# Three of a head's 64 row gathers as single-row transfers with byte offsets from registers

## The diff under test

Slots 29, 30 and 31 (tile 1, k = 13 to 15) are now fetched row by row, in twelve shares of 32 rows. SyncE has seven shares, ScalarE five: two between the diagonals of tile 3, one after them, two between the diagonals of the next head's tile 0. GpSimd issues five gathers in that ring where it issued seven. VectorE multiplies the three row numbers by 1024 before it transposes them, and the source of a transfer is a byte range of the flat table at an offset straight from a register.

```diff
...
 GROUP = 8
 GROUPS = TOPK // GROUP
 RING = NT * GROUPS
-SPT, SPK = 1, TOPK - 1
-SP_RING = GROUPS * SPT + SPK // GROUP
-SP_ROWS = 16 * P
+FAR_T, FAR_K, FAR = 1, TOPK - 3, 3
+FAR_SLOT = TOPK * FAR_T + FAR_K
+FAR_RING = FAR_SLOT // GROUP
+FAR_ROWS = 16 * P
+ROW_BYTES = 4 * 2 * D
+SP_SHARE = [(0, 0), (0, 32), (0, 64), (0, 96), (1, 0), (1, 32), (1, 64)]
+ACT_IN_LAST, ACT_ALONE, ACT_IN_FIRST = [(1, 96), (2, 0)], [(2, 32)], [(2, 64), (2, 96)]
+ACT_SHARE = ACT_IN_LAST + ACT_ALONE + ACT_IN_FIRST
 HEADS = B * NH
 HX = D + 2
 
...
         pick = sb("pick", [P, TOPK, NC])
         row_f = sb("row_f", [P, TOPK])
         row_i = sb("row_i", [P, 2, NT, TOPK], U32)
-        sp_index = sb("sp_index", [P, 2, 2 * TOPK], U32)
+        far_row = sb("far_row", [P, 32], U32)
+        far_at = sb("far_at", [P, 2, 32], U32)
         wexp = sb("wexp", [P, 2, NT, TOPK])
         wsum = sb("wsum", [P, 2, NT])
         wrec = sb("wrec", [P, NT])
...
         prec = sb("prec", [P, NT])
 
 
+        rows_bytes = rows[:, :, :].bitcast(U8)
+        table_bytes = table.bitcast(U8).rearrange("r c -> (r c)")
         wpkT_sb = rows[0:DK, 0:8, :].rearrange("p a b -> p (a b)")
         keysT_sb = rows[0:DK, 8:16, :].rearrange("p a b -> p (a b)")
         wgT_sb = [rows[:, 16 + g, 0:D] for g in range(2)]
...
         @block.sync
         def _(sp):
             sp.sem_inc(y_out, 1)
-            sp.sem_inc(sp_row_in, 1)
-            sp.sem_inc(sp_index_used, 3)
+            for i in range(FAR):
+                sp.sem_inc(far_row_in[i], 1)
+            sp.sem_inc(sp_far_at_used, 3)
+            sp.sem_inc(act_far_at_used, 3)
             sp.dma_start(xb[:, :, :], x_v[:, 0:NT, :]).then_inc(x_in, 16)
             for dst, src in graph_loads:
                 sp.dma_start(dst, src).then_inc(graph_weights_in, 16)
...
                 sp.sem_inc(turn_sp, 1)
                 sp.dma_start(out_v[:, ds(NT * b, NT), :], yb[:, :, :]).then_inc(y_out, 16)
 
-            def fetch_rows(H, par, quarters):
-
-                for q in quarters:
-                    if q == 0:
-                        sp.wait_ge(sp_index_ready, H + 1)
+            def fetch_rows(H, par, share):
+
+                for i, p0 in share:
+                    if (i, p0) == SP_SHARE[0]:
+                        sp.wait_ge(far_at_ready, H + 1)
                         sp.sem_inc(turn_sp, 1)
-                        sp.wait_ge(kv_group, GROUPS * (NT * H + SPT) + SPK // GROUP + 1)
+                        sp.wait_ge(kv_group, GROUPS * (NT * H + FAR_T) + FAR_K // GROUP + 1)
                         sp.sem_inc(turn_sp, 1)
-                    at = 32 * q + TOPK * SPT + SPK
-                    _, index = nc.values_load_multi_w_load_instructions(
-                        sp_index[at:at + 1, par, :], engines=[mybir.EngineType.SP], min_val=0,
-                        max_val=NH * NKV - 1,
+                    _, at = nc.values_load_multi_w_load_instructions(
+                        far_at[p0 + i:p0 + i + 1, par, :], engines=[mybir.EngineType.SP], min_val=0,
+                        max_val=(NH * NKV - 1) * ROW_BYTES,
                         skip_runtime_bounds_check_because="a row number is a head's offset plus two key numbers under 128")
-                    if q == 3:
-                        sp.sem_inc(sp_index_used, 1)
+                    if (i, p0) == SP_SHARE[-1]:
+                        sp.sem_inc(sp_far_at_used, 1)
                     for r in range(32):
-                        p = 32 * q + r
-                        sp.dma_start(rows[p:p + 1, TOPK * SPT + SPK, :], table[ds(index[r], 1), :])\
-                            .then_inc(sp_row_in, 16)
+                        sp.dma_start(rows_bytes[p0 + r:p0 + r + 1, FAR_SLOT + i, :],
+                                     table_bytes[ds(at[r], ROW_BYTES)].unsqueeze(0)).then_inc(far_row_in[i], 16)
 
             with sp.Fori(0, B - 1) as b:
                 load_adj(b + 1)
                 load_x(b + 1)
                 for h in range(NH):
-                    fetch_rows(NH * b + h + 1, (h + 1) % 2, (0, 1, 2))
+                    fetch_rows(NH * b + h + 1, (h + 1) % 2, SP_SHARE[:-1])
                     if h == NH - 1:
                         store_y(b)
-                    fetch_rows(NH * b + h + 1, (h + 1) % 2, (3,))
+                    fetch_rows(NH * b + h + 1, (h + 1) % 2, SP_SHARE[-1:])
             for h in range(NH - 1):
-                fetch_rows(NH * (B - 1) + h + 1, (h + 1) % 2, (0, 1, 2, 3))
+                fetch_rows(NH * (B - 1) + h + 1, (h + 1) % 2, SP_SHARE)
             for t in range(NT):
                 sp.wait_ge(y_used, B * NH + t + 1)
                 sp.dma_start(out_v[:, NT * (B - 1) + t, :], yb[:, t, :]).then_inc(y_out, 16)
...
 
                         pool.wait_ge(kv_group, GROUPS * (NT * H + t) + g + 1)
                         pool.sem_inc(turn_pool, 1)
-                        for k in range(GROUP - 1 if ring == SP_RING and not all_rows else GROUP):
+                        for k in range(GROUP - FAR if ring == FAR_RING and not all_rows else GROUP):
                             pool.indirect_dma_start(
                                 rows[:, GROUP * ring + k, :], None, table,
                                 bass.IndirectOffsetOnAxis(
...
                     if k % GROUP == 0:
                         pe.wait_ge(diag_ready, GROUPS * n + k // GROUP + 1)
                         ring = slot // GROUP
-                        if ring == SP_RING:
-                            pe.wait_ge(row_in[ring], 16 * (GROUP - 1) * (H + 1) + 16)
+                        if ring == FAR_RING:
+                            pe.wait_ge(row_in[ring], 16 * (GROUP - FAR) * (H + 1) + 16 * FAR)
                         else:
                             pe.wait_ge(row_in[ring], 16 * GROUP * (H + 1))
-                    if slot == TOPK * SPT + SPK:
-                        pe.wait_ge(sp_row_in, SP_ROWS * H + 1)
+                    if FAR_SLOT <= slot < FAR_SLOT + FAR:
+                        pe.wait_ge(far_row_in[slot - FAR_SLOT], FAR_ROWS * H + 1)
                     last = mm(kv_ps[:, 0:2 * D], diag[:, t % 2, k, :], rows[:, slot, :],
                               start=(k == 0), stop=(k == TOPK - 1))
                     if k % GROUP == GROUP - 1:
...
                 A(wexp[:, par, t, :], best[:, par, t, :], ACT.Exp, bias=nbest[:, par, t:t + 1],
                   accum_out=wsum[:, par, t:t + 1]).then_inc(wexp_ready, 1)
 
-            def diagonals(H, par, t):
+            def load_at(H, par, share):
+
+                i, p0 = share
+                if share == ACT_SHARE[0]:
+                    act.wait_ge(far_at_ready, H + 1)
+                    act.sem_inc(turn_act, 1)
+                    act.wait_ge(kv_group, GROUPS * (NT * H + FAR_T) + FAR_K // GROUP + 1)
+                    act.sem_inc(turn_act, 1)
+                _, at = nc.values_load_multi_w_load_instructions(
+                    far_at[p0 + i:p0 + i + 1, par, :], engines=[mybir.EngineType.Activation], min_val=0,
+                    max_val=(NH * NKV - 1) * ROW_BYTES,
+                    skip_runtime_bounds_check_because="a row number is a head's offset plus two key numbers under 128")
+                if share == ACT_SHARE[-1]:
+                    act.sem_inc(act_far_at_used, 1)
+                return at
+
+            def fetch_row(share, at, r):
+                i, p0 = share
+                act.dma_start(rows_bytes[p0 + r:p0 + r + 1, FAR_SLOT + i, :],
+                              table_bytes[ds(at[r], ROW_BYTES)].unsqueeze(0)).then_inc(far_row_in[i], 16)
+
+            def fetch_rows(H, par, shares):
+                for share in shares:
+                    at = load_at(H, par, share)
+                    for r in range(32):
+                        fetch_row(share, at, r)
+
+            def diagonals(H, par, t, H_rows=None, par_rows=None, shares=()):
 
 
                 if t == 0:
                     act.wait_ge(wgt_ready, H + 1)
+                if t == 0 and shares:
+                    act.sem_inc(turn_act, 1)
+                part = TOPK // max(1, len(shares))
                 for k in range(TOPK):
+                    if shares and k % part == 0:
+                        share = shares[k // part]
+                        at = load_at(H_rows, par_rows, share)
                     last = A(diag[:, t % 2, k, :], ident[:, :], ACT.Copy, scale=wgt[:, par, t, k:k + 1])
                     if k % GROUP == GROUP - 1:
                         last.then_inc(diag_ready, 1)
+                    if shares:
+                        n = 32 // part
+                        for r in range(n):
+                            fetch_row(share, at, n * (k % part) + r)
 
             def copy_kv(H, par, t):
                 act.wait_ge(kv_group, GROUPS * (NT * H + t + 1) + RING)
...
             def attend(H, par):
                 for it in range(NT):
                     row_exp(H, it)
-                diagonals(H + 1, 1 - par, 0)
```

(29 more changed lines are left out.)

## What the kernel has to compute

```python
q = (x @ Wq).reshape(b, n, HEADS, DIM) * DIM ** (-0.5)
kv_scores, indices = _pk(x, Wq_pk, pk_keys)      # softmax of 16 best, and their row numbers
ind = indices + offsets[None, None, :, None]     # offsets: head * 16384
k = jnp.einsum('bnhk,bnhkd->bnhd', kv_scores, keys_table[ind])
v = jnp.einsum('bnhk,bnhkd->bnhd', kv_scores, values_table[ind])
sim = jnp.einsum('bihd,bjhd->bhij', q, k)
sim = jnp.where(causal, sim, neg)
attn = jax.nn.softmax(sim, axis=-1)
out = jnp.einsum('bhij,bjhd->bhid', attn, v)
return out @ Wo                                  # heads side by side
```

## The kernel as it stood

| what | value |
|---|---|
| time, median of 3 runs | 10268.24 us (10266.72 to 10277.23) |
| profiled execution, time / span | 10269.66 us / 10267.9 us |
| granted TensorE clock, mean | 0.862 |
| GpSimd busy | 7658.0 us (75%) |
| TensorE matmul busy | 7364.3 us (72%) |
| VectorE busy | 5564.4 us (54%) |
| ScalarE busy | 4097.5 us (40%) |
| DMA, mean | 109 GB/s |

### One profiled run, no edit

One profiled execution on the slowest core, in us unless ns is written; L12 is line 12 of the kernel. 1 busy time (PEld: TensorE's weight loads), 2 busy tenths in 40 slices (PEclk: granted clock), 3 DMA queues, 4 the chain that ended last, 5 costly groups with the idle time before them and its releaser, 6 DMA issues.

```text
span 10267.9 us, 163257 instructions
## 1 busy us (share of the span) xinstructions
PE 7364.3 (72%) x29040; PEld 5620.2 (55%) x29040; DVE 5564.4 (54%) x23827; ACT 4097.5 (40%) x12195; POOL 7658.0 (75%) x8075
## 2 busy tenths in 40 slices
PE   6777767777677776767767677676776767777666
PEld 4555555555555555555555555555555555555544
DVE  5555555555555555555555555555555555555543
ACT  3433444344344443434444344443443444334323
POOL 3777777777777777777777777777777777777777
PEclk8888889888888888988888888898888888888888
DMA  2334333333333333343333333333333333333333
GB/s 77 107 107 114 107 113 108 107 113 107 113 108 108 112 107 114 108 113 107 107 113 108 114 107 107 114 108 113 107 107 113 108 113 107 107 114 108 108 107 102
DMA packets 447971, 1114.81 MB, mean 109 GB/s; under 512 B 146851, under 2 KB 180003, under 8 KB 446532
## 3 DMA queue, kind: packets, MB, share of 16 engines
q0 software_dynamic: 387120, 1057.61, 36.2%
q1 hardware_dynamic: 59796, 46.36, 1.6%
HBM read 1099.19 MB, written 4.19 MB: 107 GB/s over the span
## 4 chain that ended last, share of the span: by engine, by line
POOL 67%; issue 23%; PE 5%; DVE 3%; POOLq 1%; ACT 1%; DMA 0%; SPq 0%; DVEq 0%; ACTq 0%
POOL rows L309 67%; PE bank L455 2%; PE bank L468 0%; PE bank L395 0%; DMA rows<-table,row_i 0%; PE bank L385 0%; PE bank L397 0%; POOLq L306 0%; PE bank L366 0%; DVE pick L960 0%; DVE pick L963 0%; DVE row_f L966 0%; PE bank L427 0%; PE bank L437 0%; PE bank L471 0%
## 5 line engine op out<-in xcount | busy, mean ns | idle before, releaser
L309 POOL DMA_INDIRECT rows<-table,row_i x8065 | 7656.7, 949 | 2591.7 <-issue 2448.7
L455 PE MATMUL bank<-rows,diag 128*128 128x256 f32 x16384 | 4501.7, 440 | 1612.6 <-DMA rows<-table,row_i 1605.2
L455 PEld LDWEIGHTS bank<-rows,diag 128*128 128x128 f32 x16384 | 3655.7, 226 | 2425.4 <-issue 1616.3
L652 ACT ACTIVATE diag<-ident,wgt 128x128 f32<-128x128 f32 x8192 | 2441.3, 389 | 3.4 <-DVE wgt L981 3.4
L658 ACT ACTIVATE kv<-bank 128x256 f32<-128x256 f32 x512 | 195.6, 382 | 4451.7 <-PE bank L455 4451.7
L918 DVE MAX8 half<-bank 128x8 f32<-128x128 f32 x1024 | 255.8, 290 | 2007.7 <-PE bank L437 1994.5
L960 DVE TENSOR_TENSOR pick<-bank,pos 128x864 f32<-128x864 f32 x512 | 541.4, 1057 | 17.6
L963 DVE TENSOR_TENSOR pick<-pick,bank 128x864 f32<-128x864 f32 x512 | 539.4, 1054 | 17.7
L966 DVE TENSOR_REDUCE row_f<-pick 128x16 f32<-128x864 f32 x512 | 539.1, 1053 | 17.7
L468 PE MATMUL bank<-kT,qT 128*128 128x128 f32 (+3 forms) x1024 | 424.7, 500 | 172.3 <-DVE kT L999 172.3
L665 ACT ACTIVATE prob<-bank,nrow 128x128 f32<-128x128 f32 (+3 forms) x512 | 269.8, 527 | 648.5 <-DVE nrow L987 648.5
(11 more groups left out here) (132 smaller groups left out, 7944.5 us busy)
## 6 DMA issues: line engine op xcount, KB each, us to landing
rows<-table SPq DMA_DIRECT2D x16256, 1.0 KB
rows<-table,row_i POOLq DMA_INDIRECT x8065
adj_sb<-adjT SPq DMA_DIRECT2D x16, 1024.0 KB, 6.1
xb<-x_in SPq DMA_DIRECT2D x16, 256.0 KB, 6.6
out<-yb SPq DMA_DIRECT2D x15, 256.0 KB, 2.8
w_sb<-w SPq DMA_DIRECT2D x2, 1024.0 KB
rows<-wpkT SPq DMA_DIRECT2D x1, 512.0 KB
rows<-keysT SPq DMA_DIRECT2D x1, 512.0 KB
```

Source lines behind the costliest of these rows:

```text
L309: pool.indirect_dma_start(rows[:, GROUP * ring + k, :], None, table, bass.IndirectOffsetOnAxis(ap=row_i[:, par, t, GROUP * g + k:GROUP * g ...
L455: last = mm(kv_ps[:, 0:2 * D], diag[:, t % 2, k, :], rows[:, slot, :], start=(k == 0), stop=(k == TOPK - 1))
L652: last = A(diag[:, t % 2, k, :], ident[:, :], ACT.Copy, scale=wgt[:, par, t, k:k + 1])
```

## A guess before measuring

The prediction took GpSimd's gathers as the bound, with SyncE's loop level or a little over: a floor of 9950 us plus 70 us, half a microsecond a head, gave 10020 us, range 9930 to 10700.

## Timing with the edit

Run time went up by 33.5%.

The changed kernel took 13704.57 us (median of 4 runs, 13699.49 to 13716.43) against 10269.49 us before (4 runs, one more than in the table above): a ratio of 1.3345, 95% interval 1.3329 to 1.3362. It is a third slower. The profiled execution has a span of 13697.7 us, so a head takes (13697.7 - 10267.9) / 127 = 27.0 us more than before.

A forecast was written before the change was run, and what follows sets the result against it.

The forecast's parts named there:

- GpSimd's floor: GpSimd's gathers: 254 fewer at 1.253 us save 318 us, giving 9950 us, a head every 76.4 us, if other queues keep up.
- half a microsecond a head for SyncE: SyncE's loop of 77 to 79 us against GpSimd's 76.4: added to the floor as 70 us in all.
- 54 us of rows: ScalarE's queue: 160 rows and five register loads, 42 + 11.5 = 54 us a head, beside 31 to 34.5 us busy.
- The price of a row: SyncE's row issues: both helper instructions go, 0.264 us a row instead of 0.41, so 75 us for 224 rows and seven loads.
- the register load: SyncE's queue: about 2.3 us for each load between shares of rows, seven loads a head.
- aside: SyncE's row issues: if one helper instruction stays, 0.33 us a row, over 90 us a head, near 12000 us.
- strongest case: ScalarE, in order: 76 us of work plus some 9 us of waits, 85 us a head, about 10950 us; slower overall 0.36.
- The hidden diagonals: ScalarE's queue: two groups of diagonals, 9.5 us a head, should run beneath the row issues.
- The byte form: Row transfers from byte offsets: no multiplication needed, and no added cost of their own in the forecast.

## Looking back

### Why the prediction was wrong

**The main cause.** The prediction forecast 10020 us; the kernel took 13704.57. The 160 rows that ScalarE issues take 64 us of its queue in each head, register loads included, and they stand between steps that VectorE and TensorE wait for. The sum behind the forecast was GpSimd's floor and half a microsecond a head for SyncE. It had no term for ScalarE: 54 us of rows were taken to fit into a queue that was busy 32 us of a head of 80. That is the step that failed. With ScalarE's rows alone the kernel took 13438.65 us; with SyncE's 224 rows alone 11920.85 us; with neither, 9952.97 us.

**The floor: right.** The forecast was that two gathers fewer in 127 heads give 254 x 1.253 = 318 us, hence 9950 us if the queues keep up. With the three slots not fetched at all, the kernel took 9952.97 us.

**The price of a row: failed as well.** The prediction took it that a byte offset removes both helper instructions, so that a row costs 0.264 us. The multiplication (FUSED_REGOPS, 37 ns) went, the MOVE (29 ns) stayed, and a row costs 0.318 us on SyncE and (10.48 - 0.214) / 31 = 0.33 us on ScalarE. Nothing in the profile of before showed that the MOVE belonged to the multiplication. By the measured price SyncE needs 90 us for its seven shares, not 75. A smaller part of that is the register load, put at 2.3 us: SyncE's 128 rows of before, 59.97 us with three loads between them, give (59.97 - 128 x 0.41) / 3 = 2.5, and the runs (90 - 224 x 0.318) / 7 = 2.7. The prediction had this as an aside to its strongest case, "over 90 us a head, near 12000 us", and with SyncE's rows alone a head did take 92.5 us and the kernel 11920.85. So this step by itself would have missed by 1900 us. That was a plain reading of three rows of the trace and deserved to be the likeliest case: even with its optimistic price SyncE's loop came out at 77 to 79 us against a floor of 76.4. (Half a microsecond in each of 127 heads is 64 us, not the 70 that were added; that changes nothing.)

**ScalarE: the case was named, put aside and undersized.** As its strongest case to the other side the prediction put ScalarE's rows at 54 us of a head and the head at 85 us, 10950 us for the kernel. Its five shares of 32 rows took 64 us, and the head 106.5. With the right size the same sum, 32 of ScalarE's own work less 9.5 of diagonals hidden beneath the issues, 64 of rows and 9 of waits, gives 95 us. The last 11 us come with the order, which no sum of busy times holds: ScalarE waited 25.2 us a head for TensorE and VectorE, not 9. (The extra 16 us of waits are more than the missing 11; the terms were not separated further.) Two shares stand ahead of the copy of oT, the head's result that the output matmuls need; VectorE waits 26 us for what follows from it; the offsets of the next rows are ready 33 us after oT; only then can ScalarE's next share begin. With those two shares behind oT the kernel took 12833.54 us: ScalarE's waits fell to 14.5 us a head, and 22 of the 25 us of issue came back as a wait ahead of qT, the copy of the next head's queries.

**The hidden diagonals: right, and of little use.** Diagonals do run beneath the issues of rows. But a group of sixteen with 64 rows between them takes 25.5 us where it took 4.8, and TensorE needs the group.

**The clock: a small part, of which the prediction had no term.** TensorE's granted clock fell from a mean of 0.862 to 0.737. The scores, the output and the query matmuls, which other engines wait for, took 424.7, 149.7 and 210.3 us before and 567.6, 266.5 and 261.9 in the changed kernel: 311 us more, at most 2.5 of the 27 us a head by estimate. With neither queue fetching, the clock was back at 0.864 and they took 449.7, 150.3 and 206.4 us. So this part follows from the waits.

**The byte form: harmless, as assumed.** With it alone, one slot fetched by SyncE only, the kernel took 10293.56 us against 10293.39 of before on the same chip.

The Trainium skill, "DMA: Bandwidth & Descriptors", section "Issuing engines are not separate DMA queues", says that starting DMAs on several engines saves only the sequencer's time for starting them, and calls that usually small beside the transfer. Here it is the other way round. The packets of ScalarE's queue took 0.8% of the 16 DMA engines' span, about 0.09 us a row, while issuing a row took 0.33 us; all DMA together moved 82 GB/s, less than the 109 of before. Starting the single rows, with their register loads, took 64 us of a head on ScalarE and 90 us on SyncE.

```profile
q10 hardware_dynamic: 40640, 20.89, 0.8%
```

### What to carry to other kernels

An indirect gather of 128 rows costs GpSimd 1.25 us; the same 128 rows one by one cost another queue about 51 us (four shares of 12.8). Such a trade pays only as far as a queue is empty for that long and nobody waits behind it: multiply the price of a row, with all its register instructions, and the register loads, before looking at anything else, and compare with the period of the bottleneck.

An engine that is 40% busy has no 60% to give when its instructions are ordered among those that others wait for. Add the new stretch to the chain in which it stands, not to the engine's busy time.

When an in-order queue holds a long block, moving the block moves most of the wait (22 of 25 us here). Split it so that no piece is longer than the slack of the instruction behind it, or leave it out. No run here tried such a split.

### What the runs showed of the hardware

- A transfer of one row from a register's byte offset costs its queue 0.32 to 0.33 us on SyncE and on ScalarE, of which DMA_DIRECT2D shows 225 and 214 ns; a row number that has to be multiplied costs 0.41 us.
- Two queues that issue at once hardly slow each other: SyncE needed 90 us a head with ScalarE's rows and 90 without; on ScalarE a row took 0.329 us in the mean with SyncE's rows and 0.323 without.
- In the changed kernel the busiest engine, GpSimd at 54%, bound nothing. The Trainium skill, "Perfetto Trace Analysis", section "Identifying the Most-Contended Engine", takes the engine with the highest occupancy as the one to work on; in this trace the chain of waits names ScalarE's queue, at 26%, whose issues no busy share counts.
- The mean granted clock fell from 0.862 to 0.737 of 2.4 GHz as TensorE's busy share fell from 72% to 53%; with neither queue fetching it was back at 0.864. The eight output matmuls of a head took 1.16 us before, at a granted clock of 1.00 (2.4 GHz), and 2.08 us in the changed kernel, at 0.50 (1.2 GHz), after TensorE had waited 21.8 us for oT. Below, before and after: window, its length, TensorE's busy time first, the clock third from the end. The combining matmuls' time did not rise (4501.7 us before, 4028.2 after).

```profile
5062.10:5063.40 1.30, 1.16 (x8) 0.97 (x8) 0.01 (x1) 0.00 (x0) 1.00 (x2) 1.00 0.37 106
...
5060.90:5063.10 2.20, 2.08 (x8) 1.78 (x8) 0.00 (x0) 0.04 (x1) 0.00 (x0) 0.50 0.00 1
```
